# A scan's output goes to the row layout buffer to buffer, one transfer per image row

**Trace summary.** The page is one execution under the profiler, slowest core; times in us unless marked ns, Lnnn a source line. Parts: engine busy times, 40 slices in busy tenths (PEclk is TensorE's granted clock), DMA queues, the critical chain, the costliest instruction groups (busy, mean ns, idle before and its releaser), DMA issues. The chain is left out here.

```text
span 1346.3 us, 18211 instructions; the slowest of 8 cores (1340.3 to 1346.3 us)
## 1 busy us (share of the span) xinstructions
PE 1139.4 (85%) x6394; PEld 597.5 (44%) x6394; DVE 1091.0 (81%) x1236; ACT 800.0 (59%) x1412; POOL 437.2 (32%) x369
## 2 busy tenths in 40 slices
PE   4878887888887857649999679888689999999997
PEld 1333333333333322238888534453344555555553
DVE  2899999999999999725566499853488999999991
ACT  3766666666666665215555303540345999999997
POOL 0466676766667667610000000010541000000000
PEclk9898989998889998969999879977677999999999
DMA  5000000000010001031211250000050000000000
GB/s 136 1 0 9 0 12 5 15 1 16 1 16 0 17 0 16 0 57 17 32 26 25 32 205 0 0 0 1 0 139 2 2 1 9 2 9 1 10 2 9
DMA packets 36619, 27.91 MB, mean 21 GB/s; under 512 B 29795, under 2 KB 32363, under 8 KB 35888
## 3 DMA queue, kind: packets, MB, share of 16 engines
q1 hardware_dynamic: 36528, 26.74, 9.1%
HBM read 16.77 MB, written 5.24 MB: 16 GB/s over the span
## 5 line engine op out<-in xcount | busy, mean ns | idle before, releaser
L192 POOL TENSOR_TENSOR mb_weighted<-mb_states,mb_c_row 128x512 f32<-128x512 f32 x256 | 325.9, 1292 | 161.9 <-DVE mb_states L537 110.5
L1755 DVE TENSOR_REDUCE at_unit_max<-at_shared 128x1 f32<-128x1024 f32 x256 | 295.8, 1213 | 13.9 <-PE at_shared L1635 12.1
L394 PE MATMUL mb_y<-mb_weighted,mb_ident 128*128 128x512 f32 x512 | 268.8, 646 | 22.3 <-DVE mb_skip L488 19.9
L1554 ACT ACTIVATE at_probs<-at_scores 128x512 f16<-128x512 f32 x512 | 274.8, 606 | 21.6 <-PE at_scores L1663 15.0
L260 ACT ACTIVATE mb_decay<-mb_delta,mb_A 128x512 f32<-128x512 f32 x256 | 177.1, 718 | 66.9 <-DVE mb_states L537 64.7
L1663 PE MATMUL at_scores<-at_q_stack,at_k_stack 97*128 97x512 f16 x512 | 186.0, 386 | 0.1
L537 DVE TENSOR_TENSOR_SCAN mb_states<-mb_decay,mb_carry,mb_drive 128x512 f32<-128x512 f32 x128 | 163.1, 1275 | 0.2
L1674 PEld LDWEIGHTS at_out<-at_v_stack,at_probs 128*128 128x128 f16 x2048 | 116.2, 97 | 103.8 <-ACT at_probs L1554 33.9
L1635 PE MATMUL at_shared<-at_k_stack,at_q_stack 96*128 96x512 f16 x512 | 158.5, 393 | 2.7 <-DVE at_unit_max L1755 2.6
L537 DVE TENSOR_TENSOR_SCAN mb_states<-mb_decay,mb_carry,mb_b 128x512 f32<-128x512 f32 x128 | 160.5, 1254 | 0.0
L394 PEld LDWEIGHTS mb_y<-mb_weighted,mb_ident 128*128 128x128 f32 x512 | 103.9, 206 | 122.8 <-issue 64.2
(11 more groups left out here) (211 smaller groups left out, 1495.6 us busy)
## 6 DMA issues: line engine op xcount, KB each, us to landing
at_k_stack<-at_k_parts SPq DMA_DIRECT2D x24, 128.0 KB, 2.4
x<-mb_outbuf SPq DMA_DIRECT2D x8, 256.0 KB, 2.7
image<-x SPq DMA_DIRECT2D x16, 128.0 KB
x<-fr_outbuf SPq DMA_DIRECT2D x8, 256.0 KB, 2.6
dk_xpad<-x SPq DMA_DIRECT2D x8, 256.0 KB, 5.2
ak_sin<-in_sin_table SPq DMA_DIRECT2D x1, 2048.0 KB, 10.6
ak_cos<-in_cos_table SPq DMA_DIRECT2D x1, 2048.0 KB, 16.2
mb_x<-in_x SPq DMA_DIRECT2D x1, 1792.0 KB, 15.3
```

The costliest lines, as they stand in the source:

```text
L192: pool.tensor_tensor(weighted[:, n % 2, dt, :], states[:, dt, n, :], c_sb[:, n % 2, :], ALU.mult).then_inc(weighted_ready, 1)
L394: pe.matmul(y_ps[:, dt, :], ident_sb[:, :], weighted[:, n % 2, dt, :], start=n == 0, stop=n == STATES - 1).then_inc(summed, 1)
L1554: last = act.activation(probs[:, g % PROBS, j * T:(j + 1) * T], bank, ACT.Exp)
L1755: dve.tensor_reduce(unit_max[:, blk % 2, q_tile, span:span + 1], shared[:, bank, :], AX.X, ALU.max).then_inc(freed[bank], 1)
```

**Timings so far.**

| | us |
|---|---|
| time, median of 3 runs | 1340.28 |
| time of the profiled execution's slowest core (its span) | 1346.3 |
| spans of the 8 cores in it | 1340.3 to 1346.3 |
| scan stage: end of the last output | 572.90 |
| filter stage: first matmul | 588.22 |
| store of 256 KB from `outbuf`, issue to landing, median of 8 | 2.7 |
| issue of one read of 128 KB on the queue, min / median / max of 16 | 0.264 / 0.444 / 1.357 |
| TensorE busy in the span | 1139.4 (85%) |
| VectorE busy | 1091.0 (81%) |
| 16 DMA engines, mean busy share by queue 1 | 9.1% |

**Reference program.**

```python
# layer 0: a selective scan over the 4096 tokens of an image
u = einsum('oc,bchw->bohw', proj_w, x).reshape(b, c, L).transpose(0, 2, 1)
xz = u @ in_proj_w.T                       # 256 + 256 columns: xs, zg
xc = silu(causal_conv4(xs) + conv_b)
hn = exp(dt * A) * hprev + (dt * xc) * B   # 16 states of each of 256 channels
y = (sum over states of hn * C + xc * D) * silu(zg)
out = (y @ out_proj_w.T).transpose(0, 2, 1).reshape(b, c, h, w) + x
# layer 1: add a bias per channel, filter and upsample rows and columns by 2,
# leaky ReLU with a clamp, filter and downsample rows and columns by 2
# layer 2: a convolution whose filters depend on the data; layer 3: attention
```

**Change tried.** The DRAM tensor `x0` is gone. For each chunk, one transfer per image row and half of the channels goes from `outbuf` to one partition of `image_rows`: 64 partitions x 64 elements to 1 partition x 4096 elements, 16 KB; 16 transfers per chunk. SyncE issues them, except in the last chunk, where ScalarE issues the eight of the second half. `finish` now waits until all transfers of the chunk before have landed.

```diff
+        ROWS = T // SIDE
+
+        def send_row(engine, k, half, row):
+            h = half * SIDE + k * ROWS + row
+            engine.dma_start(image_rows[h:h + 1, :, :],
+                             outbuf[half * SIDE:(half + 1) * SIDE, row * SIDE:(row + 1) * SIDE]).then_inc(rows_in, 16)
...
-            def read_rows(k):
-
-                sp.wait_ge(stored[k % 2], 16 * (k // 2 + 1))
-                rows = T // SIDE
-                for half in range(2):
-                    src = out[0, half * SIDE:(half + 1) * SIDE, k * T:(k + 1) * T].rearrange("c (h w) -> h c w", w=SIDE)
-                    sp.dma_start(image_rows[half * SIDE + k * rows:half * SIDE + (k + 1) * rows, :, :],
-                                 src).then_inc(rows_in, 16)
-
             for k in range(CHUNKS):
                 sp.wait_ge(out_ready, k + 1)
-                sp.dma_start(out[0, :, k * T:(k + 1) * T], outbuf[:, :]).then_inc(stored[k % 2], 16)
-                if k:
-                    read_rows(k - 1)
-            read_rows(CHUNKS - 1)
-            sp.wait_ge(rows_in, 16 * 2 * CHUNKS)
+                for row in range(ROWS):
+                    for half in range(2):
+                        if k + 1 < CHUNKS or half == 0:
+                            send_row(sp, k, half, row)
+            sp.wait_ge(rows_in, 16 * 2 * ROWS * CHUNKS)
...
             chunk_pairs(act, body, nothing)
+            act.wait_ge(out_ready, CHUNKS)
+            for row in range(ROWS):
+                send_row(act, CHUNKS - 1, 1, row)
...
                 dve.wait_ge(out_ps, k + 1)
                 if k:
-                    dve.wait_ge(stored[(k - 1) % 2], 16 * ((k - 1) // 2 + 1))
+                    dve.wait_ge(rows_in, 16 * 2 * ROWS * k)
```

More of the change, by code:

```diff
@@ L12, in mamba_phase @@
 def mamba_phase(nc, x_in, proj_w, in_projT, conv_wT, conv_b, x_proj_cols, dt_projT, dt_b, A_log, D, out_projT,
-                next_bias, ident, row_select, out, image_rows, later_loads, prepare_filters):
+                next_bias, ident, row_select, image_rows, later_loads, prepare_filters):
     f32, bf16 = mybir.dt.float32, mybir.dt.bfloat16
@@ L82, in mamba_phase @@
         setup_act, setup_dve = sem("setup_act"), sem("setup_dve")
-        x_loaded, stored = sem("x_loaded"), [sem("stored_even"), sem("stored_odd")]
+        x_loaded = sem("x_loaded")
         later_in, rows_in = sem("later_in"), sem("rows_in")
@@ L1800, in build_program @@
     side = 64
-    x0 = nc.dram_tensor("x0", [batch, channels, tokens], f32, kind="Internal").ap()
     x1 = nc.dram_tensor("x1", [channels, side, side], f32, kind="Internal").ap()
@@ L1815, in build_program @@
                         t["dt_projT"], t["dt_b"], t["A_log"], t["D"], t["out_projT"], t["next_bias"], t["ident"],
-                        t["row_select"], x0, image_rows, loads, lambda dve: filters.prepare(dve, setup_done))
+                        t["row_select"], image_rows, loads, lambda dve: filters.prepare(dve, setup_done))
         attention = AttentionConstants(whole, nc, t["gn_w"], t["gn_b"], t["w_qkv"], t["w_qkvT"], t["b_qkv"],
```

**Effect.** The kernel now needs 0.54% less time.

The kernel takes 1332.35 us (median of 4 runs) where the kernel before takes 1339.85 us in the same comparison: 0.9946 of it, 95% interval 0.993 to 0.9962, so 5.1 to 9.4 us less.

The account below looks back on a forecast made before the run. The prediction took the bare handover from scan to filter stage, 15.3 us without compute, as what the change acts on; the filter stage would start at 583 instead of 588.22 us, so 1340.3 - 5.2 = 1335.1 us, range 1331.5 to 1338.5.

Parts of the forecast that it names:

- Only the last of eight chunks lies on the path: Scan: earlier chunks' output goes out while VectorE works; only the last chunk's handover, 15.3 us without compute, delays the filter stage.
- The reads of chunk 6 add 1,024 pieces to the handover: Handover: chunk 6's reads, issued behind chunk 7's store, run there too; four reads make 2,048 pieces, 1,024 remain after the change.
- The store and its wait, 3.4 us up to the third read, go away: Handover: the change removes the DRAM store and its wait, 3.4 us from the last output at 572.90 us to the third read.
- An issue costs about 0.46 us: Handover: each of the sixteen transfers, eight per queue on SyncE and ScalarE, takes about 0.46 us to issue (0.92 for two).
- If the queues run side by side, 3.7 us; if they hinder each other, 7.4 us: Handover: issue time for the sixteen transfers on two queues; with 2 us landing, data is there between 578.6 and 582.3 us.
- The data is there at 581 us, and then 2 us for the barrier: End of handover: data taken as landed at 581 us, filter stage starts at 583 us, 5.2 us earlier than before.
- Slower, if the sixteen run one behind the other at 1.36 us: Handover: serial transfers need 22 us plus landing 2, filter starts near 599 us, time about 1351 us; chance of slower 0.06.
- The other stages are as they were: Outside the handover: no other stage changes, so only the 5.2 us come off 1340.3 us.

**Why the prediction was right, and where its terms were off.**

The forecast was 1335.1 us (1331.5 to 1338.5), measured were 1332.35 us. The change saved 7.5 us by the medians (5.1 to 9.4) where 5.2 were forecast.

**What made the kernel faster:** the handover from the scan to the filter stage, in which no engine computes, went from 14.0 to 7.5 us on the median core (15.3 to 7.9 on the slowest cores of the two profiles). The single largest part isn't the way around DRAM but what was queued there: the kernel before issued the reads of chunk 6, the last but one, behind the store of chunk 7, the last, and so in the handover. With those reads moved ahead and the DRAM path kept, the handover was 10.3 us and the kernel took 1333.85 us instead of 1338.49. The 6.5 us close in three steps: 3.7 us for the reads of chunk 6 (14.0 to 10.3), 0.65 us for sixteen buffer transfers in place of two reads from DRAM (10.3 to 9.65, the handover with the store and its wait put back into the changed kernel), 2.15 us for the store's round trip (9.65 to 7.5). Each handover is the median of 8 cores in one profile (two for the changed kernel); with the reads moved ahead the cores lay between 9.3 and 11.2 us, so the 0.65 us are uncertain. The steps were taken in this order alone; in another order the parts might come out otherwise.

Point by point:

- *Only the last of eight chunks lies on the path.* Right: the last output ended at 571.3 us before and at 571.6 and 570.3 us in the two profiles of the changed kernel (medians of the cores), though SyncE's queue now issues 16 transfers per chunk during the scan, at about 0.6 us each.
- *The reads of chunk 6 add 1,024 pieces to the handover.* Right, and measured: taken out alone they gave 3.7 us.
- *The store and its wait, 3.4 us up to the third read, go away.* They did, but the size was misread, without harm to the sum, which doesn't use it: put back alone, they cost 2.15 us (9.65 us of handover against 7.5, 1333.23 us against 1332.05). The 3.4 us run to the issue of the fourth read, at 576.3 us; the third, the one that waited, was issued at 576.0, which is 3.1 us behind the output. With the reads of chunk 6 moved ahead it was 2.2 us on the median core, where the kernel before has 2.7.
- *An issue costs about 0.46 us.* Mis-sized: a transfer from 64 partitions to one took 0.61 us of its queue alone and 0.62 and 0.72 us with both queues at work. The price had been read from another shape of transfer: a read of 128 KB from DRAM.
- *If the queues run side by side, 3.7 us; if they hinder each other, 7.4 us.* They run side by side: both eights were issued in 5.75 us and not 3.7, while all sixteen on SyncE took 9.82 us, and the handover 12.0 us. The Trainium skill, "DMA: Bandwidth & Descriptors", section "Issuing engines are not separate DMA queues", says that starting transfers from several engines saves only the time on the issuing sequencer, usually small beside the transfer. The mechanism agrees with these runs; the size doesn't: for transfers of 16 KB that time was the pace, and two queues were worth 4.5 us of handover and 3.0 us of time.
- *The data is there at 581 us, and then 2 us for the barrier.* This is the step that made the forecast too small a gain. The landing was counted once behind the last issue and again in the 2 us. From the end of the last issue to the first filter matmul it is 2.0 us in all on the median core; on the slowest it is 2.1 us, 1.6 us until the data has landed and 0.5 us to leave the block. The 2 us had been read off the DMA share of the kernel before, where the reads' landing follows the last visible bytes. The forecast handover was 10.1 us, the measured one 7.9 on the slowest core: of the 2.2 us between them the exit of the block is 1.5, the landing, forecast 8.1 us behind the output and measured 7.3, the other 0.8. That the landing came out so near is in part luck: the forecast lay between the two cases at 0.46 us an issue, and the case that happened would have given 5.7 us by that price; the dearer issues made up for most of the allowance.
- *Slower, if the sixteen run one behind the other at 1.36 us.* It didn't happen. Even on one queue they took 0.61 us each.
- *The other stages are as they were.* So by the times: 6.5 us of handover on the median core stand against 6.4 us (1338.49 to 1332.05) and 7.5 us of time in the two comparisons. The profile of the kernel before had TensorE's clock lower in later stages (701 ns for a matmul that takes 592 ns in all later profiles, one of them of a kernel that still goes through DRAM; a mean clock of 0.909 to 0.914 over its cores, where the timed runs of the same kernel have 0.923 to 0.934). By spans alone one would have found 15.5 us.

The number of DMA engines on a transfer was not in the forecast. The handover of the kernel before has 2,224 packets: 2,048 pieces, 128 of the store and 48 more; that of the changed kernel has 1,280 on its two queues: 1,024 pieces and 256 more, 16 per transfer. If the extra ones are one per engine and transfer, and the store takes 16, 32 are left for four reads, 8 each. The Trainium skill, "DMA: Bandwidth & Descriptors", section "Why a DMA increments its semaphore by 16 and not by 1", says that each engine that takes part posts its own increment and that their number is the largest, up to 16, that divides, on both sides of the transfer, the slowest dimension that is longer than 1. By that rule a read of 8 rows runs on 8 engines and a row's transfer, from 64 partitions, on 16. The counts of this case agree. What it was worth isn't shown apart; with the store's wait in both kernels, the reads and the row transfers differ by only 0.65 us, as the second are held back by their issues.

**What to carry to other kernels.**

At the end of a stage, look at what is in the DMA queue behind the last output: work of an earlier chunk that is free in the loop lands in the one place where everybody waits, and here moving it (a change of the order of three lines) gave 3.7 of 6.5 us. Where a transfer has to be cut into many small ones, count issues before bytes and split them over the queues whose engines have nothing left to do. And when a handover is priced, count its landing once: behind the last issue come one landing and the exit of the block.

**What the runs showed of the hardware.**

- A transfer of 16 KB, buffer to buffer, from 64 partitions to one, takes 0.61 us of SyncE's queue when that issues alone and lands 2.1 us (median) after its issue; sixteen of them on one queue move 25 GB/s, eight each on two queues 49 GB/s.
- Pieces of 256 B have far shorter packets from buffer to buffer than from DRAM: at 48 GB/s the share of the DMA engines was 0.24, at 41 to 46 GB/s it was 0.72 in the handover of the kernel before. The share adds up the packets' times. If the reads run on 8 engines each, as the packet counts suggest, 0.72 isn't how full the engines were; no run settles it.
- A store of 256 KB landed more slowly with reads issued behind it: each core's median over its eight stores was 2.3 to 3.1 us in the kernel before and 2.0 to 2.4 us with the reads issued only once the store had landed. It was not so on every core: four cores lost 0.3 to 1.1 us, the other four at most 0.4.
